# Cross attention in two 64-row strips, weighted sums two steps at a time, maxima of 2x482 columns, all sequences written out

**Profile.** The page is one execution under the profiler, slowest core; times in us unless marked ns, Lnnn a source line. Parts: engine busy times, 40 slices in busy tenths (PEclk is TensorE's granted clock), DMA queues, the critical chain, the costliest instruction groups (busy, mean ns, idle before and its releaser), DMA issues. The chain is left out here.

```text
span 4158.6 us, 132565 instructions
## 1 busy us (share of the span) xinstructions
PE 3631.8 (87%) x45995; PEld 2080.7 (50%) x45995; DVE 2682.7 (65%) x4488; ACT 2256.6 (54%) x5276; POOL 1019.6 (25%) x1240
## 2 busy tenths in 40 slices
PE   7886999999999999983358876999989999999997
PEld 5663554555555554532247763554444444444454
DVE  5556666666666666758856465766666666666673
ACT  4562665666666665662224331655555655555665
POOL 3323322223222322201100003332222223322210
PEclk9996999999999999995678876999999999999998
DMA  0004544344444444410010004444443444444431
GB/s 19 18 16 102 110 93 99 88 101 99 92 99 99 100 93 94 97 38 19 16 42 12 16 14 100 102 94 92 89 95 86 87 97 92 93 91 91 93 75 57
DMA packets 256945, 312.87 MB, mean 75 GB/s; under 512 B 137746, under 2 KB 200250, under 8 KB 256218
## 3 DMA queue, kind: packets, MB, share of 16 engines
q1 hardware_dynamic: 249786, 301.21, 32.5%
q10 hardware_dynamic: 6560, 3.28, 0.3%
HBM read 213.21 MB, written 90.73 MB: 73 GB/s over the span
## 5 line engine op out<-in xcount | busy, mean ns | idle before, releaser
L555 DVE TENSOR_REDUCE xa_max_parts<-xa_m_bank 100x1 f32<-100x722 f32 x2048 | 1837.6, 909 | 980.2 <-PE xa_m_bank L394 951.6
L511 ACT ACTIVATE xa_probs<-xa_s_bank 128x400 f32<-128x400 f32 (+1 forms) x3072 | 1545.3, 505 | 1082.1 <-PE xa_s_bank L408 1030.1
L408 PE MATMUL xa_s_bank<-xa_q_exp,xa_kop 128*128 128x200 bf16 (+1 forms) x6144 | 1068.8, 258 | 139.0 <-issue 139.0
L430 PE MATMUL xa_o_bank<-xa_probs,xa_v_op 128*9 128x100 f32 x24576 | 1096.2, 253 | 1.5 <-ACT xa_o_t L505 1.0
L394 PE MATMUL xa_m_bank<-xa_kop,xa_q_max 128*100 128x361 bf16 x4096 | 1012.3, 330 | 7.5 <-DVE xa_max_parts L555 7.1
L430 PEld LDWEIGHTS xa_o_bank<-xa_probs,xa_v_op 128*9 128x9 f32 x24576 | 367.8, 88 | 749.3 <-issue 409.6
L408 PEld LDWEIGHTS xa_s_bank<-xa_q_exp,xa_kop 128*128 128x128 bf16 (+1 forms) x6144 | 363.2, 98 | 658.5 <-issue 605.0
L394 PEld LDWEIGHTS xa_m_bank<-xa_kop,xa_q_max 128*100 128x100 bf16 x4096 | 433.1, 128 | 75.4 <-issue 45.5
L622 POOL TENSOR_TENSOR xa_rstd<-xa_var_eps,xa_expo 100x1 f32<-100x1 f32 x64 | 35.0, 546 | 1141.0 <-DVE xa_var_eps L578 1141.0
L616 POOL COPY xa_q_exp<-xa_q_max 128x1600 bf16<-128x1600 bf16 x64 | 97.1, 1518 | 676.9 <-PE xa_s_bank L408 676.9
L379 PE MATMUL xa_misc<-xa_wv,xa_ctx_rows 96*128 96x128 f32 (+1 forms) x1536 | 222.7, 286 | 8.0 <-ACT xa_v_rows L472 5.4
(11 more groups left out here) (222 smaller groups left out, 3331.2 us busy)
## 6 DMA issues: line engine op xcount, KB each, us to landing
k_scratch<-xa_kparts SPq DMA_DIRECT2D x128, 541.5 KB, 5.6
xa_kop<-k_scratch SPq DMA_DIRECT2D x512, 135.4 KB
xa_kop<-k_scratch SPq DMA_DIRECT2D x512, 90.2 KB
xa_ctx_rows<-ctx_t SPq DMA_DIRECT2D x64, 541.5 KB, 5.1
xa_kop<-k_scratch SPq DMA_DIRECT2D x512, 45.1 KB
xa_q_max<-q_scratch SPq DMA_DIRECT2D x128, 75.0 KB, 2.8
xa_q_exp<-xa_shift SPq DMA_DIRECT2D x512, 0.8 KB
q_scratch<-xa_qparts SPq DMA_DIRECT2D x128, 37.5 KB, 2.2
```

The source lines that it names most:

```text
L408: last = pe.matmul(s_bank[s % 2][0:m, Q * j:Q * (j + 2)], kop[:, par, h // 2, 128 * t:128 * t + m], q_exp[:, par, h:h + 2, :], start=True, ...
L430: last = pe.matmul(o_bank[32 * j:32 * j + HD + 1, Q * g:Q * (g + 1)], v_op[0:m, par, t, 4 * g + j, :], probs[0:m, s % NP, Q * j:Q * (j + 1 ...
L511: nc.scalar.activation(probs[0:m, s % NP, :], s_bank[s % 2][0:m, 0:4 * Q], ACT.Exp, scale=SCALE).then_inc(exp_done, 1)
L555: nc.vector.tensor_reduce(max_parts[:, h, half:half + 1], m_bank[p % 2][0:Q, :, 0:PIECE], AX.XY, ALU.max).then_inc(max_taken, 1)
```

**Old kernel.**

| what | before |
|---|---|
| time, median of 3 runs | 4165.16 us (4159.67 to 4166.37) |
| profiled execution, its own time | 4160.42 us |
| its span | 4158.6 us |
| its mean granted TensorE clock | 0.913 |
| PE busy | 3631.8 us (87%), 45995 matmuls |
| PEld busy | 2080.7 us (50%) |
| DVE busy | 2682.7 us (65%) |
| ACT busy | 2256.6 us (54%) |
| POOL busy | 1019.6 us (25%) |
| data moved by DMA | 312.87 MB |

**Reference program.**

```python
q = (x @ Wq).reshape(B, N, HEADS, hd).transpose(0, 2, 1, 3)
k = (context @ Wk).reshape(B, M, HEADS, hd).transpose(0, 2, 1, 3)
v = (context @ Wv).reshape(B, M, HEADS, hd).transpose(0, 2, 1, 3)
scores = jnp.einsum('bhid,bhjd->bhij', q, k) * scale
scores = jnp.where(context_mask[:, None, None, :], scores, max_neg)
attn = jax.nn.softmax(scores, axis=-1)
out = jnp.einsum('bhij,bhjd->bhid', attn, v)
out = out.transpose(0, 2, 1, 3).reshape(B, N, DIM)
return out @ Wo
...
x = _layernorm(x + _L0_attn_ref(...))
x = _layernorm(x + _L0_xattn_ref(x, ctx_768, mask_BxS2_bf1, ...))
x = _layernorm(x + _L0_ffn_ref(...))
x = _layernorm(x + _L1_attn_ref(...))
x = _layernorm(x + _L1_xattn_ref(x, ctx_768, ...))
x = _layernorm(x + _L1_ffn_ref(...))
```

**Change tried.** Heads lie in the two 64-row halves (strips) of the array so that a score matmul contracts over 51 rows of one strip; group g of four heads is in strip g % 2. A step's scores are four matmuls of 100 columns in that strip. The maxima come from 482-column matmuls in the other strip, one ahead of each step's scores; VectorE reduces two of them in one instruction. Two steps make a unit: maxima, scores, maxima, scores, then a part of a `misc` use, then the weighted sums of the two steps of the unit before. Values are projected two sequences later, from a second load of the context, and ScalarE copies them straight to where they are used, where before it took two copies. `q_exp` and `q_max` have half the size, keys are padded to 12 x 128, the loads of keys are by strip, the rows of Wo are permuted, and the loop is gone: all 32 sequences are written out.

```diff
-    PIECE = HALF // 2
     KCH = 482
     NCH = 3
...
+    UNITS = STEPS // 2
+    PER_G = KT // 2
...
+    MCH = 3
+    MW = -(-S2 // MCH)
+    ROWS = 51
+    assert KCH * NCH >= S2 and KT % 2 == 0 and 4 * MCH == KT and MW <= 512
...
-        tmpl = sb("tmpl", [128, H])
-        kop = sb("kop", [128, 2, HP, S2], BF16)
-        q_max = sb("q_max", [128, 2, H, Q], BF16)
-        q_exp = sb("q_exp", [128, 2, H, Q], BF16)
-        ctx_rows = sb("ctx_rows", [C, S2])
+        tmpl = sb("tmpl", [128, HP])
+        kop = sb("kop", [128, 2, HP, S2P], BF16)
+        q_max = sb("q_max", [128, 2, HP, Q], BF16)
+        q_exp = sb("q_exp", [128, 2, HP, Q], BF16)
+        ctx_k = sb("ctx_k", [C, S2])
+        ctx_v = sb("ctx_v", [C, S2])
...
-        U_A, U_B, U_C, U_D = 2 + NCH + 3, 1, 1, 3
+        U_A, U_B, U_C, U_D = 2 + NCH, 1 + 3, 1, 3
...
+                if self.C:
+                    u += [("max_rows1", 0, 1, 1)]
                 if self.D:
-                    u += [("turn_back", 0, 1)]
-                if self.C:
-                    u += [("max_rows1", 0, 5)]
+                    u += [("turn_back", 0, 2, 2), ("att_t", 0, 5, 1)]
+                if self.A:
+                    u += [("x_t", 0, 6, 1)]
                 if self.D:
-                    u += [("att_t", 0, 9)]
+                    u += [("proj_o", 0, 7, 1)]
                 if self.A:
-                    u += [("x_t", 0, 12)]
-                if self.D:
-                    u += [("proj_o", 0, 14)]
-                if self.A:
-                    u += [("q", 0, 17)] + [("k", c, 20 + 3 * c) for c in range(NCH)]
-                    u += [("v", 0, 29), ("v", 1, 32)]
+                    u += [("q", 0, 8, 1)] + [("k", c, 9 + 2 * c, 2) for c in range(NCH)]
...
-            for k in range(-3, 1):
-                body(Step(0, k))
-            with eng.Fori(0, (B - 4) // 2) as i:
-                for k in (1, 2):
-                    body(Step(i, k))
-            for k in range(B - 3, B + 1):
-                body(Step(0, k))
-        def pieces_at(s):
-            return range(PIECES * s // STEPS, PIECES * (s + 1) // STEPS)
+            for n in range(-3, B + 1):
+                body(Step(n))
...
-                for strip in range(2):
-                    row = 64 * strip
-                    for parts in (3, 2, 1):
-                        rows = HD * parts
-                        sp.dma_start(kop[row:row + rows, par, 2 * g:2 * g + 2, :],
-                                     k_scratch[b, strip, 0:rows, 2 * g:2 * g + 2, :]).then_inc(kop_in[par][g], 16)
-                        row += rows
+                p0, row = 4 * (g // 2), 64 * (g % 2)
+                for parts in (3, 2, 1):
+                    rows = HD * parts
+                    sp.dma_start(kop[row:row + rows, par, p0:p0 + 4, 0:S2],
+                                 k_scratch[b, g % 2, 0:rows, p0:p0 + 4, :]).then_inc(kop_in[par][g], 16)
+                    row += rows
                 if mask_rows is not None:
-                    sp.dma_start(kop[50:115:64, par, 2 * g:2 * g + 2, :],
...
-            def max_piece(st, p):
-                h, half = divmod(p, 2)
-                par = st.par(1)
-                if p == 0:
-                    wait(pe, q_in[par], st.in_parity(1, 16 * N_QDMA))
-                if p % 8 == 0:
-                    wait(pe, kop_in[par][p // 8], st.in_parity(1, 16 * N_KDMA))
...
-                for j in range(2):
-                    k0 = HALF * half + PIECE * j
-                    last = pe.matmul(m_bank[p % 2][0:Q, j, 0:PIECE], q_max[:, par, h, :],
-                                     kop[:, par, h // 2, k0:k0 + PIECE], start=True, stop=True)
...
+            def max_chunk(st, u, j):
+                g, x = divmod(2 * u + j, KT)
+                i, c = divmod(x, MCH)
+                par, strip, p = st.par(1), 1 - g % 2, 4 * (g // 2) + i
+                rows = strip_rows(strip)
+                if j == 0:
+                    if u == 0:
+                        wait(pe, q_in[par], st.in_parity(1, 16 * N_QDMA), passed["pe"])
+                    if u % PER_G == 0:
+                        wait(pe, kop_in[par][2 * (g // 2) + strip], st.in_parity(1, 16 * N_KDMA), passed["pe"])
+                    wait(pe, max_taken, st.count(1, UNITS, u - 1), passed["pe"])
+                k0 = (MW - 1) * c
+                return pe.matmul(m_bank[u % 2][0:Q, j, 0:MW], q_max[rows, par, p, :], kop[rows, par, p, k0:k0 + MW],
+                                 start=True, stop=True)
...
             def scores(st, s):
                 g, t = divmod(s, KT)
-                par = st.par(0)
+                par, p0, rows = st.par(0), 4 * (g // 2), strip_rows(g % 2)
                 if s in (0, STEPS // 2):
-                    wait(pe, shift_in[2 * s // STEPS], st.count(0, 64, 64))
-                wait(pe, exp_done, st.count(0, STEPS, s - 1))
-                m = 128 if t < KT - 1 else KREM
-                for j in (0, 2):
-                    h = 4 * g + j
-                    last = pe.matmul(s_bank[s % 2][0:m, Q * j:Q * (j + 2)], kop[:, par, h // 2, 128 * t:128 * t + m],
-                                     q_exp[:, par, h:h + 2, :], start=True, stop=True)
+                    wait(pe, shift_in[2 * s // STEPS], st.count(0, 64, 64), passed["pe"])
+                wait(pe, exp_done, st.count(0, STEPS, s - 1), passed["pe"])
+                for j in range(4):
+                    last = pe.matmul(s_bank[s % 2][:, Q * j:Q * (j + 1)], kop[rows, par, p0 + j, 128 * t:128 * (t + 1)],
+                                     q_exp[rows, par, p0 + j, :], start=True, stop=True)
                 last.then_inc(st_ready, 1)
...
+                    last = pe.matmul(o_bank[32 * j:32 * j + HD + 1, Q * g:Q * (g + 1)],
+                                     v_op[:, par, t, 2 * (4 * (g // 2) + j) + g % 2, :],
+                                     probs[:, s % NP, Q * j:Q * (j + 1)], start=(t == 0), stop=(t == KT - 1))
...
-                todo = list(st.todo)
-                for s in range(STEPS + LAG):
-                    if st.C and s < STEPS:
-                        scores(st, s)
-                    if st.B and s < STEPS:
-                        for p in pieces_at(s):
-                            max_piece(st, p)
-                    while todo and todo[0][2] == s:
-                        use_misc(st, *todo.pop(0)[:2])
-                    if st.C and s >= LAG:
-                        weigh(st, s - LAG)
-                assert not todo
+                for u in range(UNITS):
+                    for j in range(2):
+                        if st.B:
+                            last = max_chunk(st, u, j)
+                            if j == 1:
+                                last.then_inc(max_scores, 1)
+                        if st.C:
+                            scores(st, 2 * u + j)
+                    for use in st.at(u):
+                        use_misc(st, *use)
+                    if u == 0 and st.D:
+                        weigh(st, -1, STEPS - 2)
+                        weigh(st, -1, STEPS - 1)
+                    elif u > 0 and st.C:
...
+            def exponentials(st, s):
+                act.wait_ge(st_ready, st.count(0, STEPS, s + 1))
+                wait(act, pv_done, st.count(0, STEPS, s + 1 - NP))
+                nc.scalar.activation(probs[:, s % NP, :], s_bank[s % 2][:, 0:4 * Q], ACT.Exp,
+                                     scale=SCALE).then_inc(exp_done, 1)
...
+                for u in range(UNITS):
+                    for name, c in st.after(u):
+                        take_misc(st, name, c)
+                    if st.C:
+                        exponentials(st, 2 * u)
+                        exponentials(st, 2 * u + 1)
+                    if u == 0 and st.D:
+                        take_o(st, -1, NQ - 1)
+                    elif u > 0 and u % PER_G == 0 and st.C:
+                        take_o(st, 0, u // PER_G - 1)
...
-                            nc.vector.tensor_reduce(max_parts[:, h, half:half + 1], m_bank[p % 2][0:Q, :, 0:PIECE],
-                                                    AX.XY, ALU.max).then_inc(max_taken, 1)
...
+                        nc.vector.tensor_reduce(parts[:, 2 * u:2 * u + 2], m_bank[u % 2][0:Q, :, 0:MW],
+                                                AX.X, ALU.max).then_inc(max_taken, 1)
```

More of the change, by code:

```diff
@@ L157, in cross_attention @@
         x_new_ready = sem("x_new_ready")
-        U_A, U_B, U_C, U_D = 2 + NCH + 3, 1, 1, 3
+        U_A, U_B, U_C, U_D = 2 + NCH, 1 + 3, 1, 3
         SPLIT = 4
-        N_KDMA = 2 * 3 + (mask_rows is not None)
+        N_KDMA = 3 + (mask_rows is not None)
         N_QDMA = 2
@@ L227, in used, with at, after, strip_rows @@
                 return self.uses + (at + 1)
-        def run(eng, body):
-            for k in range(-3, 1):
-                body(Step(0, k))
-            with eng.Fori(0, (B - 4) // 2) as i:
-                for k in (1, 2):
-                    body(Step(i, k))
```

(150 more changed lines are left out.)

95 lines of the change are left out of this document (38 added, 57 removed).

**Outcome.** The kernel now needs 11.3% more time.

The changed kernel takes 4682.2 us (median of 4 runs, 4615.61 to 4755.39) against 4165.76 us before: ratio 1.113, interval 1.105 to 1.121. The ratio, and the differences further on, are taken from its two runs within 1.5% of the fastest (4615.61 and 4654.51, in the middle 4635 us), so they lie a little under those of the medians. It is slower, where 3443 us were forecast. The profiled execution took 4654.51 us, with a span of 4652.7 us and a mean granted clock of 0.668, where it was 0.913 before.

The account below looks back on a forecast made before the run. TensorE was taken to bound both cross-attention layers: a unit's 1.97 us less 0.24 and 0.40, plus 0.10 and 0.07 for waits, gives 1.50; 1536 units make 2304 us, with 1139 untouched 3443 us (8 in 10: 3310 to 3660).

Parts of the forecast that it names:

- The sum: Both cross-attention layers: 1536 units of two steps at 1.50 us each make 2304 us, 722 less than before.
- Overlap of the strips: Cross-attention units: 964 columns of maxima run in one strip while scores run in the other, saving 0.40 us a unit.
- Fewer changes of shape: TensorE, per unit: two of four changes between full array and column strips go, at 0.12 us each, saving 0.24 us.
- four weight loads in place of two: TensorE, per unit of two steps: the additional weight loads add about 0.10 us.
- VectorE at 1.16 us a reduction: VectorE, per unit: one reduction of 964 elements takes about 1.16 us, close to the unit's time; 0.07 us added for waits.
- Writing out the loop: Loop over sequences: writing it out was priced at nothing.
- The 0.21 us a step: Cross-attention steps before the change: 0.985 us less a mean of 0.77 us, put down to small uses of the misc bank.
- The way to the other side: Strips: matmuls do not overlap, each hand-over costs 0.12 us; a unit 2.31 us, time 4690 us; chance of slower 0.05.

**Why the prediction was wrong.**

**The cause of the outcome is TensorE's clock.** With maxima and scores in two overlapped half-height strips, the clock stays at half long after a stall of TensorE. Between 440 and 1800 us of the trace it was low for 1053 of 1360 us, against 61 us in the kernel before; the mean over the kernel fell from 0.913 to 0.668, and the kernel became 11% slower although at the full clock it does a unit of two steps in 1.55 us instead of 1.97. At half clock a unit takes 2.49 us. With full-height matmuls in the same two-step, written-out code, nine stalls of 1.6 to 4.4 us each cost a low stretch of 3.4 us, where in the changed kernel the median is 49.5; that run's time, 4674 us, was set by another wait that its edit brought in, 598 us for late loads. Four full-height idle matmuls added to each unit took the changed kernel from 4635 to 4383 us with the clock at 0.82, and four half-height ones to 4847 us at 0.70. By the Trainium skill, TensorE: Matmul & The Clock Gate, section Part 1, the low clock is the default and activity releases it; here the trace differs, and it decides: TensorE worked on the overlapped strips without a stop for 171 us, and the clock stayed at half.

**The step that failed.** The sum took 1536 units at 1.50 us, and so took the full clock of the old rows for granted in a kernel whose matmuls use the array in another way. The unit itself came close, 1.55 us where it ran at that clock, and a full-clock sequence of 37.3 us would give 64 x 37.3 + 1139 = 3526 us, an estimate inside the range. But most units ran at half clock and took 2.49 us.

**Overlap of the strips: right.** Maxima and scores were said to run side by side and save 0.40 us a unit. They start within 0.01 us of each other, and both steps are through in 0.54 us, where before the scores of two steps and their share of the maxima took 2 x 0.28 + 0.40 = 0.96.

**Fewer changes of shape (0.24 us a unit less), four weight loads in place of two (0.10 more): close in sum.** The two parts were not measured apart. The unit came out 0.05 us over the forecast of 1.50.

**VectorE at 1.16 us a reduction, close to the limit: right in size,** 1160 ns, though the rate of the old row, 909 ns for 722 elements, gives 1.21 us for 964, so the number does not follow from that rate alone. Since TensorE slowed down, VectorE waited 1517.7 us for it.

**Writing out the loop priced at nothing: wrong.** The kernel before with its loop written out alone took 3960.4 us, 205 us less (ratio 0.951). The stalls at each turn and the low clock behind them went: 80 us in the first cross-attention layer, and 126 us in the second, where a turn has two stalls and a low stretch of 10.2 us. The 0.21 us a step that the prediction put down to the small uses of `misc` held this loss too; without the loop a step takes 43.7 / 48 = 0.91 us, not 0.985. Against that kernel the strips and units cost about 675 us. In the changed kernel writing out brought no such gain: with the loop put back it took 4615 us.

**The way to the other side: right time, wrong reason.** It was said that without overlap, and with a loss at each hand-over between strips, the time would be 4690 us. The kernel took 4682, and that is luck: the strips overlap, and the maxima of a second step start 0.24 us after those of the first, which leaves no room for two hand-overs of 0.12 us beside the columns. A time that agrees is no evidence for its mechanism.

**What stays open.** It is open why the instructions of TensorE come late in the changed kernel. All 22 of its stalls between 440 and 1800 us ended 1.3 to 2.1 us after a 16 KB transfer of instructions, but the written-out kernel before has as many such transfers there (144 against 138) and no stall. Key loads have a part: with most of their bytes left out, the stalls summed to 19 us instead of 56. Nor is it settled whether the height of the matmuls or the time that overlap hides keeps the clock low; both runs with full-height matmuls also have more work that nothing overlaps.

**What to carry to other kernels.**

A saving on TensorE that comes from using less of the array at a time has to be priced at both clock levels, since the clock of the old profile belongs to the old matmuls; here 21% less time a unit at full clock became 26% more at half. After such a change, read the granted clock first, and look at how long it stays low after each stall. A loop's turn can cost more than it seems, as a stall and as the low clock behind it: written out, this kernel gained 4.9% with nothing else changed.

**What the runs showed of the hardware.**

- The clock stayed at half for 171 us (521 to 692 us) in which TensorE did not stop once, and for 181 us with one stall of 2.76 us in them (152.24 of 155 us busy between 1105 and 1260 us). Busy time alone does not tell whether it comes back.
- Short stalls can lose the clock: one of 1.28 us did in the changed kernel (two others of 1.28 us did not), and one of 1.00 us in the changed kernel with most bytes of its key loads left out.
- The top of a loop's turn held TensorE up for about 4.2 us in the kernel before, and for 8.0 to 12.4 us in the changed kernel with its loop put back.
- Stalls that the profile puts down to "issue" can be late instructions: in all seven traces that have such stalls, each of the 147 of at least 1 us between 440 and 1800 us ended 1.2 to 2.3 us after a 16 KB transfer of the queue q8 had ended.
- Work that computes nothing, four full-height matmuls in each unit, made the changed kernel 5% faster than it was without them (4383 against 4635 us).
